# Moving the feed-forward's last product behind the turn of q in a fused attention and feed-forward kernel

**Profile.** How to read it: one execution, slowest core, us unless ns; L and a number is a source line. 1 busy time by engine, 2 the same in 40 slices (tenths; PEclk the granted TensorE clock), 3 DMA queues, 4 the chain that set the end, 5 groups by cost and what they waited for, 6 DMA issues and landing times. The chain is left out here.

```text
span 4076.2 us, 95477 instructions
## 1 busy us (share of the span) xinstructions
PE 3589.4 (88%) x32642; PEld 2812.0 (69%) x32642; DVE 3103.0 (76%) x6161; ACT 2977.1 (73%) x5852; POOL 2580.8 (63%) x3164
## 2 busy tenths in 40 slices
PE   5777699998999998989998989998989999999996
PEld 3454477776777776777777767777777777777774
DVE  7997777777777777777778777777777777777774
ACT  4654477777777777777777777777777777777774
POOL 2333576676666776766766767766667666677672
PEclk9998799999999999999999999999999999999997
DMA  1000200000100000100000100000100000000000
GB/s 51 0 0 0 57 5 1 0 0 5 25 2 0 0 0 5 25 2 0 0 0 5 25 2 0 0 0 5 25 2 0 0 1 5 3 1 0 0 1 21
DMA packets 29158, 28.16 MB, mean 7 GB/s; under 512 B 8596, under 2 KB 26306, under 8 KB 27618
## 3 DMA queue, kind: packets, MB, share of 16 engines
q1 hardware_dynamic: 28898, 24.85, 2.4%
HBM read 22.75 MB, written 2.10 MB: 6 GB/s over the span
## 5 line engine op out<-in xcount | busy, mean ns | idle before, releaser
L1164 POOL TENSOR_TENSOR b_qk<-b_qk,b_other 128x512 f32<-128x512 f32 x768 | 967.1, 1282 | 381.5 <-DVE b_other L899 381.5
L1171 POOL TENSOR_TENSOR b_qk<-b_qk,b_inv 128x512 f32<-128x512 f32 x768 | 778.2, 1045 | 597.7 <-DVE b_inv L946 597.7
L897 DVE TENSOR_TENSOR b_qk<-b_proj,b_table 128x512 f32<-128x512 f32 x768 | 526.3, 685 | 425.0 <-ACT b_sq L1021 393.7
L1282 PE MATMUL b_mix<-b_y,b_wvo 128*128 128x128 f32 x6144 | 758.7, 277 | 0.7 <-ACT b_y L1041 0.7
L1282 PEld LDWEIGHTS b_mix<-b_y,b_wvo 128*128 128x128 f32 x6144 | 726.7, 194 | 1.5 <-ACT b_y L1041 1.5
L1041 ACT ACTIVATE b_y<-b_mix 128x512 f32<-128x512 f32 x768 | 420.1, 607 | 219.4 <-PE b_mix L1252 218.8
L899 DVE TENSOR_TENSOR b_other<-b_proj,b_table 128x512 f32<-128x512 f32 x768 | 521.8, 679 | 0.0
L1241 PE MATMUL b_turned<-ident,b_qk 128*128 128x128 f32 x3072 | 413.8, 279 | 108.7 <-ACT b_keys L1111 95.3
L1241 PEld LDWEIGHTS b_turned<-ident,b_qk 128*128 128x128 f32 x3072 | 357.0, 143 | 197.2 <-POOL b_qk L1171 149.0
L1021 ACT ACTIVATE b_sq<-b_proj 128x512 f32<-128x512 f32 x768 | 424.3, 601 | 93.1 <-PE b_proj L1225 84.5
L902 DVE TENSOR_REDUCE b_ss<-b_sq 128x8 f32<-128x512 f32 x768 | 486.6, 674 | 0.0
(11 more groups left out here) (209 smaller groups left out, 6394.6 us busy)
## 6 DMA issues: line engine op xcount, KB each, us to landing
b_wqk<-in_Wqkv_dram SPq DMA_DIRECT2D x6, 1024.0 KB, 5.4
b_wvT<-in_WvT_dram SPq DMA_DIRECT2D x6, 512.0 KB, 7.8
b_wo<-in_Wo_dram SPq DMA_DIRECT2D x6, 512.0 KB, 9.5
a_xin<-in_xT_dram SPq DMA_DIRECT2D x1, 2048.0 KB, 7.6
a_xtok<-in_x_dram SPq DMA_DIRECT2D x8, 256.0 KB, 6.7
out_dram<-c_tok SPq DMA_DIRECT2D x8, 256.0 KB, 2.3
b_wqk<-in_W_dram SPq DMA_DIRECT2D x6, 341.0 KB, 2.9
b_qk_scale<-in_qk_scale_dram SPq DMA_DIRECT2D x6, 128.0 KB, 5.4
```

Of the source, the lines that this page charges most:

```text
L897: dve.tensor_tensor(qk[:, i, j, :].rearrange("p (h c d) -> p h c d", c=2, d=DH // 2), heads, cos, ALU.mult)
L1164: pool.tensor_tensor(qk[:, i, j, :], qk[:, i, j, :], other[:, j, :], ALU.add).then_inc(rope_summed.sem, 1)
L1171: pool.tensor_tensor(x, x, inv[:, i, 8 * j:8 * j + 8].unsqueeze(2).to_broadcast([P, 8, DH]), ALU.mult).then_inc(normed.sem, 1)
L1282: mm = pe.matmul(mix[:, 0, 0:P], wvo[:, 2 * c + h, :], y[:, c, h, :], start=(h == 0 and c == 0), stop=(h == 1 and c == PAIRS - 1))
```

**Old kernel.**

| what | value |
|---|---|
| time, median of 3 | 4070.56 us (4067.26 to 4074.21) |
| the profiled execution's own time | 4078.25 us |
| its span in the profile | 4076.2 us |
| TensorE matmul busy (PE) | 3589.4 us, 88% |
| VectorE busy (DVE) | 3103.0 us, 76% |
| ScalarE busy (ACT) | 2977.1 us, 73% |
| GpSimd busy (POOL) | 2580.8 us, 63% |
| mean granted TensorE clock | 0.971 |

**Computes.**

```python
def attn_layer(x, Wqkv, qs, ksc, Wo):
    q, k, v = split(x @ Wqkv)                 # 16 heads of 64
    q, k = rotary(l2norm(q) * qs), rotary(l2norm(k) * ksc)
    out = local_attention(q, k, v)            # window 32, looks one window back
    return out.reshape(b, n, INNER) @ Wo

def ffn_layer(x, g, bln, W1, b1, W2, b2):
    xn = (x - mu) / jnp.sqrt(var + 1e-05) * g + bln
    a, gate = jnp.split(xn @ W1 + b1, 2, -1)
    return a * jax.nn.gelu(gate, approximate=False) @ W2 + b2
```

**Modification.** In TensorE's `body`, the product of `hid` with `w2` (six matmul instructions, once per sample) is issued after `project(2, t)`, `project(3, t)`, `turn_qk(2)` and `turn_qk(3)` instead of ahead of them. Its waits and its semaphore go with it. Nothing else is edited.

```diff
                     if l3:
                         map_heads(0)
-                    if older is not None and t == 0:
-                        wait(pe, placed, n - 3 if l3 else (it - 1) * TILES - 1)
-                        pe.wait_ge(w2_loaded.sem, (layer - 1 if first or second else layer) * 32 + 32)
-                        for c, (c0, rows) in enumerate(CHUNKS):
-                            wait(pe, hidden, it - 2, c)
-                            mm = pe.matmul(mix[:, 1, :], w2[0:rows, c, :], hid[0:rows, c, :], start=(c == 0), stop=(c == 2))
-                        mm.then_inc(f_out.sem, 1)
                     if prev and t == 3:
...
                     if cur:
                         project(2, t)
                         project(3, t)
                     if l1:
                         turn_qk(2)
                         turn_qk(3)
+                    if older is not None and t == 0:
+                        wait(pe, placed, n - 3 if l3 else (it - 1) * TILES - 1)
+                        pe.wait_ge(w2_loaded.sem, (layer - 1 if first or second else layer) * 32 + 32)
+                        for c, (c0, rows) in enumerate(CHUNKS):
+                            wait(pe, hidden, it - 2, c)
+                            mm = pe.matmul(mix[:, 1, :], w2[0:rows, c, :], hid[0:rows, c, :], start=(c == 0), stop=(c == 2))
+                        mm.then_inc(f_out.sem, 1)
                     if l3:
                         map_heads(1)
```

**Predicted.** The prediction took TensorE to bound the kernel where the change acts: 0.3 to 0.65 us lost per sample, at about 0.48 us 41 times, is 20 us, giving 4090 us, with a range of 4077 to 4101 us.

**Effect.** New time over old: 1.0114, so slower.

| what | before | after |
|---|---|---|
| time, median of 4 and 4 runs on the same chip | 4072.39 us (4067.26 to 4074.26) | 4118.09 us (4116.63 to 4119.16) |
| ratio, 95% interval | | 1.0114 (1.0096 to 1.0132) |
| span of the profiled execution | 4076.2 us | 4114.6 us |
| mean granted TensorE clock | 0.971 | 0.971 |

What follows compares the result with a forecast made beforehand.

Steps and rivals of the forecast that it cites:

- Slower, by uncovered waits: Round 0, third and fourth quarters: TensorE waits for VectorE's rotations without the W2 product ahead; slower by over 0.2%, chance 0.83.
- The earlier quarters were slack: Third and fourth quarters come 2 us or less earlier for ScalarE, VectorE and GpSimd, taken to gain nothing.
- The strongest way to the other side: Earlier q and k shorten TensorE's 0.3 to 0.7 us waits in later rounds, some 0.7 us per sample: about 4061 us.
- The loss per ordinary sample: Round 0 on TensorE: 4.25 to 4.65 us up to the next start against 3.98 us before, 0.3 to 0.65 us lost.
- 2.05 us for the two quarters: Third and fourth quarters on TensorE, from 2062.95 to about 2065.0 us, with the fourth waiting until about 2064.3.
- The term that was too small: The W2 product on TensorE behind the turns: 2.2 us to the next start, or 2.6 us with its tail.
- The count of like samples: Samples 1 to 7 of six layers but for the first: 41 times about 0.48 us, 20 us together.
- the layer's first sample: At a layer's first sample the projections start late and everything shifts alike, so nothing is counted.

**Why the prediction named the right side and missed the size.**

**The cause.** The measured outcome, 45.7 us slower (ratio 1.0114), comes from TensorE losing cover. The feed-forward's last product (the W2 product, which the change moved) had filled the time in which VectorE is late with the rotations that free the two PSUM banks for the third and fourth projected quarters. With the second half of the head map put in its old place, and the product left in its new one, the kernel took 4074.87 us, 6.1 us above the kernel before, and an ordinary sample (one of the third to eighth of a layer) lost nothing: 8.43 us from the head map to the turn of the weights, as before the change.

**Slower, by uncovered waits: right.** The prediction said that the third quarter would start at once, that the fourth would wait for the second rotation, and that nothing behind them would give the time back. The trace after shows a delay of under 0.1 us for the third and a wait of 0.22 us before the fourth, which starts 1.19 us after the third where 0.77 to 0.79 us is usual elsewhere in the same trace. The earlier quarters were slack, as it said: VectorE's idle time for the squares fell by 50.4 us (393.7 to 343.3 us), while its idle time for scores and head map rose by 50.4 and 35.5 us. The strongest way to the other side, that earlier quarters would shorten TensorE's waits in later rounds, did not come: its wait for the keys is 94.6 us where it was 95.3 us.

**The loss per ordinary sample: a little too small.** The prediction took 0.3 to 0.65 us, likeliest 0.48 us; it is 0.68 us. Its 2.05 us for the two quarters was close to the truth (about 2.1 us from the head map's end to the turns). The term that was too small is the product itself: it was given 2.2 to 2.6 us, and it takes 2.58 us from its start to the next row, near the upper bound. In the order before, part of it showed only as a stretched first matmul of the quarter behind it, so the start-to-start time of 2.18 us was no measure of it. This alone would not have spoiled the forecast: 41 x 0.68 = 28 us above 4070.56 us is 4098 us, inside the range of 4077 to 4101 us.

**The count of like samples: the step that failed.** The prediction counted 41 samples as alike. Five of them, the second sample of each layer but the first, are not: there VectorE copies vectors and splits W1 (the feed-forward's first weights, into a high and a low part) ahead of the first rotation, the third quarter waits 1.80 us, and 4.19 us are lost in the last layer (3.95 to 4.25 us in the five) instead of 0.68 us. With the product put back in these five alone the kernel was 24.0 us above the kernel before, so they hold nearly half of the loss. With VectorE's extra work moved out of the way the changed kernel took 4105.74 us, 31.1 us above the kernel before with the same move (4074.68 us). The prediction looked at the layer's first sample, where nothing changes, and read the second as an ordinary one; the timeline of VectorE at that place before the change has the split of W1 directly ahead of the rotations. The first rotation ended at 3491.26 us, 1.75 us after the head map's half that stands ahead of the product (3489.51 us).

**The clock: not in the prediction.** Where TensorE waits 1.80 us, closely behind another wait of 1.05 us, its granted clock falls from 1.00 to a mean of 0.70 over the next 4 us, and eight transposes take 1.91 us instead of 1.03 us. With one extra product of 1.02 us inside that wait the clock stayed at 1.00, the third quarter started no sooner, and the sample was 1.62 us shorter; that kernel took 4110.64 us, 40.2 us above the kernel before. The Trainium skill, page "TensorE: Matmul & The Clock Gate", section "Part 1: The HAM clock gate", says that a gate sets the array's clock by how busy the engine has been; by that statement the trace agrees, with 1.00 granted behind the filled wait and 0.70 behind the empty one.

**The sum.** 36 x 0.68 + 5 x 4.19 = 45.5 us, of which the slower clock is about 5 x 1.6 = 8 us. Its closeness to the 45.7 us measured is luck. The two profiled executions are 38.4 us apart: in them four of the 36 samples, the third of layers 2 to 5, lost nothing. TensorE ran there at a lower granted clock in all four before the change (0.63 to 0.81 over 8 us) and in two of them after it. In seven profiled executions, of both orders of the product and of edits to them, that clock was low at none to four of these four places, and what decides it stays open.

**What to carry to other kernels.**

An instruction with no wait of its own may be doing a job by where it stands: before it is moved, find what its follower waits for, and compare the end of that with the start the follower would have. Do this at every kind of place in the loop and not in the steady one alone; the rare rounds, where a layer's weights are prepared on another engine, held nearly half of the loss in 5 of 41 places. If work must leave such a place, put other ready work there: the head map's second half (1.8 us) did as well as the product in ordinary samples.

**What the runs showed of the hardware that was not expected.**

Work added inside a wait that another engine ends made the stretch around it shorter: with one extra product of 1.02 us in a wait of 1.80 us, the five stretches took 10.98 to 10.99 us instead of 12.40 to 12.67 us, since TensorE kept its upper clock level of 2.4 GHz through what was left of the wait (0.94 us). The kernel took 4110.64 us with the extra products and 4118.09 us without (40.2 and 45.7 us above their own runs of the kernel before, with intervals that overlap). A wait of 0.22 us, as in the ordinary samples, left the clock at 1.00.

The idle time that the waits view books for a matmul is less than the delay of its work: 0.22 us were booked before the fourth quarter, which came 0.4 us late against its usual distance of 0.78 us from the third. It books 17.7 us more after the change, in two profiled executions that are 38.4 us apart.
